# A recommendation tower with field-pair products: head weights first, paced kernel loads, 16 gather cells and four quarters

## The diff under test

The batch goes in four pieces of 256 samples. The gather buffer keeps its size but is cut into 16 cells of 256 samples, in place of 8 slots of 512. Every take of the first piece has one field pair; the last four shared one before. The head's weights are computed ahead of the first take, and their inputs are loaded right behind the ids. Each of the first kernel blocks but one is loaded only after the field pair before it has been gathered, and the rows of the head's inputs that are not needed early are loaded behind the seventeenth block.

```diff
@@ -18,7 +18,7 @@
 PAIR_ORDER = tuple(range(FPAIRS - 1, -1, -1))
 
 
-PIECES = ((0, 256), (256, 256), (512, 512))
+PIECES = ((0, 256), (256, 256), (512, 256), (768, 256))
 
 
 
@@ -49,7 +49,7 @@
 LOADS = len(PIECES) * LOADS_A_PIECE
 LOAD_COLS = UNITS_A_LOAD * P
 KERNEL_SLOTS = 8
-GATHER_SLOTS = 8
+GATHER_CELLS = 16
 BANK_PAIRS = 3
 BANK_COLS = 2 * HALF
 
@@ -114,15 +114,29 @@
 
 
 
+
 GATHERS = [(piece, m) for piece in range(len(PIECES)) for m in PAIR_ORDER]
-EARLY_PAIRS = 12
 TAKES = []
 for _piece, (_, _width) in enumerate(PIECES):
     _at = 0
     while _at < FPAIRS:
-        _count = 1 if _piece == 0 and _at < EARLY_PAIRS else BANK_COLS // _width
+        _count = 1 if _piece == 0 else BANK_COLS // _width
         TAKES.append((_piece, sorted(PAIR_ORDER[_at:_at + _count])))
         _at += _count
+GATHER_COLS = 2 * P
+GATHER_CELL, GATHER_BEFORE, GATHERED_TILES = [], [], []
+_next, _holder, _tiles = 0, [None] * GATHER_CELLS, [0] * GATHER_CELLS
+for _n, (_piece, _m) in enumerate(GATHERS):
+    _count = PIECES[_piece][1] // GATHER_COLS
+    GATHER_CELL.append(_next)
+
+    GATHER_BEFORE.append([_holder[c] for c in range(_next, _next + _count) if _holder[c] is not None])
+
+    _tiles[_next] += 2 * (PIECES[_piece][1] // P)
+    GATHERED_TILES.append(_tiles[_next])
+    for _c in range(_next, _next + _count):
+        _holder[_c] = _n
+    _next = (_next + _count) % GATHER_CELLS
 TAKE_OF_PAIR = {(piece, m): k for k, (piece, pairs) in enumerate(TAKES) for m in pairs}
 
 
@@ -137,8 +151,8 @@
         TAKES_BEFORE_SUMS.setdefault(max(k for k in REDUCE_AFTER if k < _first), []).append(_k)
 
 
-FILLS = [("take", 0), ("weights", 0), ("weights", 1)]
-FILL_OF_STEP, FILL_OF_TAKE = [], {0: 0}
+FILLS = [("weights", 0), ("weights", 1), ("take", 0)]
+FILL_OF_STEP, FILL_OF_TAKE = [], {0: 2}
 for _k in range(len(STEPS)):
     for _take in TAKES_BEFORE_STEP.get(_k, []):
         FILL_OF_TAKE[_take] = len(FILLS)
@@ -196,7 +210,7 @@
             return ctx.enter_context(nc.semaphore(name))
 
         ids_sb = sb("ids_sb", [P, B_TILES * FIELDS], i32)
-        gathered = sb("gathered", [P, GATHER_SLOTS, HALF // P, P])
+        gathered = sb("gathered", [P, GATHER_CELLS * GATHER_COLS // P, P])
         fields = sb("fields", [P, FPAIRS, BATCH])
         kernels = sb("kernels", [P, KERNEL_SLOTS, LOAD_COLS])
         products = sb("products", [P, CELLS * CELL])
@@ -231,7 +245,7 @@
         selector_zeroed = sem("selector_zeroed")
         selector_ready = sem("selector_ready")
         kernel_loaded = [sem(f"kernel_loaded{i}") for i in range(KERNEL_SLOTS)]
-        pair_gathered = [sem(f"pair_gathered{i}") for i in range(GATHER_SLOTS)]
+        pair_gathered = [sem(f"pair_gathered{i}") for i in range(GATHER_CELLS)]
         filled = sem("filled")
         take_copied = sem("take_copied")
         head_weights_ready = sem("head_weights_ready")
@@ -294,37 +308,42 @@
                 sp.dma_start(dst, src[0:Z_DIM, :].rearrange("(t p) c -> p t c", p=P)
                              ).then_inc(head_inputs_loaded, 16)
 
+            def load_head_rows():
+                sp.wait_ge(sums_zeroed, 1)
+                for s in range(4):
+                    row = 32 * s + 2 * LAST_POSITIONS
+                    sp.dma_start(sums[row:row + DENSE_ROWS, ROW_TILES - 1, :],
+                                 dense_t[DENSE_ROWS * s:DENSE_ROWS * (s + 1), :]).then_inc(dense_loaded, 16)
+                sp.dma_start(b_top2_sb[:, :], b_top2).then_inc(weights_loaded, 16)
+                sp.dma_start(w_top3_sb[:, :], w_top3).then_inc(weights_loaded, 16)
+                sp.dma_start(w_top2_sb[:, :, :], w_top2.rearrange("(t p) c -> p t c", p=P)
+                             ).then_inc(weights_loaded, 16)
+
+                sp.wait_ge(head_weights_ready, 2)
+                for s in range(4):
+                    row = 32 * s + 2 * LAST_POSITIONS
+                    sp.dma_start(w_head[row:row + DENSE_ROWS, ROW_TILES - 1, :],
+                                 w_top1[Z_DIM + DENSE_ROWS * s:Z_DIM + DENSE_ROWS * (s + 1), :]
+                                 ).then_inc(weights_loaded, 16)
+
             sp.dma_start(ids_sb[:, :], ids).then_inc(ids_loaded, 16)
+            load_head_input(w_top1, w_top1_sb)
+            load_head_input(w_rows, w_rows_sb)
             sp.dma_start(b_rec_sb[:, :], b_rec).then_inc(head_inputs_loaded, 16)
             sp.dma_start(b_top1_sb[:, :], b_top1).then_inc(head_inputs_loaded, 16)
-            load_head_input(w_top1, w_top1_sb)
-            load_head_input(w_rows, w_rows_sb)
             sp.dma_start(identity_sb[:, :], identity).then_inc(identity_loaded, 16)
-            for load in range(KERNEL_SLOTS):
+            load_kernels(0)
+            for load in range(1, KERNEL_SLOTS):
+
+                sp.wait_ge(pair_gathered[GATHER_CELL[load - 1]], 16 * GATHERED_TILES[load - 1])
                 load_kernels(load)
-
-            sp.wait_ge(sums_zeroed, 1)
-            for s in range(4):
-                row = 32 * s + 2 * LAST_POSITIONS
-                sp.dma_start(sums[row:row + DENSE_ROWS, ROW_TILES - 1, :],
-                             dense_t[DENSE_ROWS * s:DENSE_ROWS * (s + 1), :]).then_inc(dense_loaded, 16)
-            sp.dma_start(b_top2_sb[:, :], b_top2).then_inc(weights_loaded, 16)
-            sp.dma_start(w_top3_sb[:, :], w_top3).then_inc(weights_loaded, 16)
-            sp.dma_start(w_top2_sb[:, :, :], w_top2.rearrange("(t p) c -> p t c", p=P)
-                         ).then_inc(weights_loaded, 16)
-
-
-            sp.wait_ge(head_weights_ready, 2)
-            for s in range(4):
-                row = 32 * s + 2 * LAST_POSITIONS
-                sp.dma_start(w_head[row:row + DENSE_ROWS, ROW_TILES - 1, :],
-                             w_top1[Z_DIM + DENSE_ROWS * s:Z_DIM + DENSE_ROWS * (s + 1), :]
-                             ).then_inc(weights_loaded, 16)
 
             for load in range(KERNEL_SLOTS, LOADS):
 
                 sp.wait_ge(filled, FILL_OF_STEP[last_step_of_load(load - KERNEL_SLOTS)] + 1)
                 load_kernels(load)
+                if load == 2 * KERNEL_SLOTS:
+                    load_head_rows()
             stored = out.rearrange("b o -> o b")
             sp.wait_ge(first_y_ready, 1)
             sp.dma_start(stored[:, half_columns(0)], y_row[:, half_columns(0)]).then_inc(y_stored, 16)
@@ -336,19 +355,19 @@
         def _(pool):
             pool.wait_ge(ids_loaded, 16)
             for n, (piece, m) in enumerate(GATHERS):
-                slot = n % GATHER_SLOTS
-                if n >= GATHER_SLOTS:
-
-                    pool.wait_ge(filled, FILL_OF_TAKE[TAKE_OF_PAIR[GATHERS[n - GATHER_SLOTS]]] + 1)
                 first, width = PIECES[piece]
+                cell = GATHER_CELL[n]
+                if GATHER_BEFORE[n]:
+
+                    pool.wait_ge(filled, max(FILL_OF_TAKE[TAKE_OF_PAIR[GATHERS[old]]] for old in GATHER_BEFORE[n]) + 1)
                 for odd in range(2):
                     field = 2 * m + odd
                     for t in range(width // P):
                         column = (first // P + t) * FIELDS + field
                         nc.gpsimd.indirect_dma_start(
-                            gathered[:, slot, t, EMB * odd:EMB * (odd + 1)], None, tables[field],
+                            gathered[:, GATHER_COLS // P * cell + t, EMB * odd:EMB * (odd + 1)], None, tables[field],
                             bass.IndirectOffsetOnAxis(ap=ids_sb[:, column:column + 1], axis=0),
-                        ).then_inc(pair_gathered[slot], 16)
+                        ).then_inc(pair_gathered[cell], 16)
 
         @block.scalar
         def _(act):
@@ -371,9 +390,9 @@
                 nc.scalar.activation(sums[:, g // POSITIONS, columns_of(piece)], sums_bank(piece, g // POSITIONS),
                                      ACT.Copy).then_inc(sums_copied, 1)
 
+            copy_weights(0, 0)
+            copy_weights(1, 1)
             copy_take(0)
-            copy_weights(0, 1)
-            copy_weights(1, 2)
             for k in range(len(STEPS)):
                 for take in TAKES_BEFORE_STEP.get(k, []) + TAKES_BEFORE_SUMS.get(k, []):
                     copy_take(take)
@@ -500,7 +519,6 @@
                     pe.wait_ge(head_copied, HEAD_COPIED[FILLS[before][1]])
 
             def make_head_bias():
-                pe.wait_ge(head_inputs_loaded, 16 * 4)
                 for t in range(H1_TILES):
                     for part in range(2):
                         last = matmul(row_sums[:, 0, t:t + 1], w_top1_sb[:, part, P * t:P * (t + 1)],
@@ -523,14 +541,12 @@
                 wait_bank_pair(fill)
                 for m in reversed(pairs):
                     n = GATHERS.index((piece, m))
-                    slot = n % GATHER_SLOTS
-
-                    rows = sum(PIECES[p][1] for p, _ in GATHERS[slot:n + 1:GATHER_SLOTS])
-                    pe.wait_ge(pair_gathered[slot], 16 * 2 * (rows // P))
+                    cell = GATHER_CELL[n]
```

(10 more changed lines are left out.)

## What the kernel has to compute

```python
e = jnp.stack([tbl_0[ids[:, 0]], ..., tbl_31[ids[:, 31]]], axis=1)   # 1024 x 32 x 64
rows, cols = np.triu_indices(32, k=1)
pij = jnp.einsum('bpe,dpe,bpd->bp', e[:, rows, :], kernel, e[:, cols, :])   # kernel 64 x 496 x 64
z = pij @ W.T + b                                                     # W 256 x 496
h = jnp.concatenate([z, dense_ctx], axis=1)                           # 256 + 16
h = jnp.maximum(h @ W_top1 + b_top1, 0.0)                             # 512
h = jnp.maximum(h @ W_top2 + b_top2, 0.0)                             # 256
y = h @ W_top3                                                        # 1024 x 1
```

## Where the time went without the edit

| what | us |
|---|---|
| time, median of 3 (range) | 461.46 (460.73 to 462.01) |
| profiled execution: its own time, its span | 459.14, 457.2 |
| TensorE matmul busy | 430.1 (94% of the span) |
| L627 unit products, all; those at 512 columns; so those at 256 | 244.5; 120.0; 124.5 |
| L553 sums over partitions, all; those at 512 columns; so those at 256 | 120.3; 59.6; 60.7 |
| VectorE busy | 303.4 (66%) |
| GpSimd busy, 256 gathers | 241.9 (53%) |
| chain that ended last: TensorE, GpSimd, issue, DMA | 76%, 15%, 5%, 2% |
| first matmul; the 16 matmuls of the head weights | at 13.24; 16.96 to 26.45 |

### Profiler output for the unedited kernel

One profiled execution on the slowest core, in us unless ns is written; L12 is line 12 of the kernel. 1 busy time (PEld: TensorE's weight loads), 2 busy tenths in 40 slices (PEclk: granted clock), 3 DMA queues, 4 the chain that ended last, 5 costly groups with the idle time before them and its releaser, 6 DMA issues.

```text
span 457.2 us, 7737 instructions
## 1 busy us (share of the span) xinstructions
PE 430.1 (94%) x3312; PEld 222.1 (49%) x3312; DVE 303.4 (66%) x286; ACT 34.3 (8%) x55; POOL 241.9 (53%) x260
## 2 busy tenths in 40 slices
PE   0887999799999999999999999999999999999997
PEld 0545566577667767676633333333333333334443
DVE  0037566588878787888778878878788788870000
ACT  1020010000010000000100000000100000001213
POOL 5777777777567777777777777777400000000000
PEclk9999899999999999999999999999999999999999
DMA  7524343344434444445432222322211100000000
GB/s 260 127 52 120 77 115 99 84 124 127 121 98 121 107 129 109 123 119 128 113 72 73 72 50 72 77 71 75 61 47 51 42 23 1 1 0 0 1 0 0
DMA packets 24053, 35.94 MB, mean 79 GB/s; under 512 B 6322, under 2 KB 7090, under 8 KB 24020
## 3 DMA queue, kind: packets, MB, share of 16 engines
q1 hardware_dynamic: 15828, 27.05, 19.8%
q0 software_dynamic: 8192, 8.40, 9.9%
HBM read 35.43 MB, written 0.00 MB: 78 GB/s over the span
## 4 chain that ended last, share of the span: by engine, by line
PE 76%; POOL 15%; issue 5%; DMA 2%; DVE 1%; ACT 0%; DVEq 0%
PE banks L627 42%; PE row_sums L553 22%; POOL gathered L348 15%; PE banks L576 6%; PE banks L587 3%; PE banks L532 3%; DMA gathered<-in_tbl,ids_sb 2%; DMA ids_sb<-in_ids 0%; DVE products L461 0%; PE banks L599 0%; DVE products L467 0%; DVE products L469 0%; ACT fields L394 0%; DVEq L188 0%; DVE fields L478 0%
## 5 line engine op out<-in xcount | busy, mean ns | idle before, releaser
L348 POOL DMA_INDIRECT gathered<-in_tbl,ids_sb x256 | 241.7, 944 | 84.1 <-issue 75.0
L627 PE MATMUL banks<-fields,kernels 64*128 64x256 f32 (+1 forms) x1536 | 244.5, 460 | 4.5 <-DVE products L461 2.4
L627 PEld LDWEIGHTS banks<-fields,kernels 64*128 64x128 f32 x1536 | 140.4, 187 | 105.7 <-DVE products L455 40.7
L455 DVE TENSOR_TENSOR products<-banks,fields 128x1024 f32<-128x1024 f32 (+1 forms) x128 | 144.4, 1183 | 35.9 <-PE banks L627 35.9
L461 DVE TENSOR_TENSOR products<-banks,fields 128x1024 f32<-128x1024 f32 x116 | 134.8, 1215 | 50.0 <-PE banks L627 49.9
L553 PE MATMUL row_sums<-products,selector 128*32 128x256 f32 (+1 forms) x1488 | 120.3, 456 | 0.0
L553 PEld LDWEIGHTS row_sums<-products,selector 128*32 128x32 f32 x1488 | 42.1, 110 | 64.9 <-issue 32.0
L532 PE MATMUL banks<-identity_sb,gathered 128*128 128x128 f32 x128 | 19.9, 286 | 19.5 <-DMA gathered<-in_tbl,ids_sb 19.5
L363 ACT ACTIVATE fields<-banks 128x1024 f32<-128x1024 f32 (+1 forms) x25 | 17.8, 717 | 245.3 <-PE banks L532 245.3
L532 PEld LDWEIGHTS banks<-identity_sb,gathered 128*128 128x128 f32 x128 | 13.7, 142 | 31.4 <-issue 16.4
L576 PE MATMUL banks<-sums,w_head 128*128 128x512 f32 x64 | 27.9, 594 | 0.0
(11 more groups left out here) (18 smaller groups left out, 21.9 us busy)
## 6 DMA issues: line engine op xcount, KB each, us to landing
kernels<-in_kernel_stream SPq DMA_DIRECT2D x96, 256.0 KB, 2.7
gathered<-in_tbl,ids_sb POOLq DMA_INDIRECT x256
fields<-in_w_top SPq DMA_DIRECT2D x1, 512.0 KB, 3.7
fields<-in_w_rows SPq DMA_DIRECT2D x1, 512.0 KB, 4.6
w_top_sb<-in_w_top SPq DMA_DIRECT2D x1, 512.0 KB
ids_sb<-in_ids SPq DMA_DIRECT2D x1, 128.0 KB, 2.1
identity_sb<-in_identity SPq DMA_DIRECT2D x1, 64.0 KB, 4.2
sums<-in_dense_t SPq DMA_DIRECT2D x4, 16.0 KB
```

Source lines behind the costliest of these rows:

```text
L348: nc.gpsimd.indirect_dma_start(gathered[:, slot, t, EMB * odd:EMB * (odd + 1)], None, tables[field], bass.IndirectOffsetOnAxis(ap=ids_sb[: ...
L455: nc.vector.tensor_tensor(made, inner[:, 0, :, :], second, ALU.mult).then_inc(product_ready, 1)
L627: last = matmul(bank_pair(FILL_OF_STEP[k])[:, chunk, width * i:width * (i + 1)], kernels[rows, load % KERNEL_SLOTS, at:at + P], fields[row ...
```

## Timing with the edit

The kernel needs nearly the same time, 0.35% less.

The changed kernel takes 460.22 us (median of 20 runs, 458.07 to 461.07); the kernel before, beside it, 460.94 us (20 runs). The ratio is 0.9965, with a 95% interval of 0.9952 to 0.9979: 0.35% faster, or 1.6 us. It goes by the means, 459.57 and 461.16 us; the medians lie only 0.72 us apart, because the 20 times fall into two groups, nine from 458.07 to 458.56 us and eleven from 460.20 to 461.07 us. The profiled execution, 460.73 us with a span of 458.9 us, is of the upper group, while the one of the kernel before (459.14 us) lay under all 20 of its timed runs. So the two traces show where work stands, but their spans are not to be subtracted.

What follows compares the result with a forecast made beforehand. TensorE was taken to bound the kernel almost throughout, with GpSimd's gather chain ahead only in the first quarter of the batch. The terms -2.8 - 1.4 - 0.9 + 2.5 = -2.6 us gave 458.9 us, range 454.5 to 463 us.

Steps and rivals of the forecast that it cites:

- The wait for the last four pairs: First quarter, 70 to 100 us: pairs taken singly feed TensorE earlier; of 3.29 us idle, 2.8 us counted as gained.
- The landing of the eighth pair: First quarter's gathers: spreading the early kernel loads may shorten the 3.36 us landing towards 2.44 us, about 0.9 us gained.
- The run ahead of 16 cells: After the change of piece: smaller cells let gathers run further ahead, ending idle of 0.29 + 1.07 us; 1.4 us gained.
- The narrow form: Second half of the batch: products and sums at 256 columns instead of 512, charged 2.5 us of a 5.6 us difference.
- The head's weights first: Before the eighth pair: earlier head weights fill idle time only, since TensorE had caught up with the gathers; counted as nothing.
- The sum: Whole kernel: -2.8 - 1.4 - 0.9 + 2.5 = -2.6 us, forecast as 458.9 us.
- The feared way to the other side: Narrow form costs its full 5.6 us, sparser start stretches first pairs' work: about 464 us; slower overall had chance 0.18.

## Looking back

### Why the prediction came out right, and where its sum was off

**The main cause.** The kernel is 0.35% faster because the last four field pairs of the first quarter of the batch are now transposed one by one, as each arrives, where TensorE stood until the sixteenth pair had landed at 84.4 us. With that alone put into the kernel before, it took 457.57 us against 460.77 us beside it, ratio 0.9938 (0.9915 to 0.9961), or 2.9 us; with that alone taken out of the changed kernel it took 462.38 us, ratio 1.0023. The rest of the change gave some of this back.

**The wait for the last four pairs.** The prediction counted 2.8 us for it, as idle time that comes back; 2.9 us was measured, and the agreement is partly luck. Singles do not return the whole wait: the kernel before with the singles alone reached the end of the first quarter at 135.78 us, only 1.81 us ahead of the trace in which TensorE had stood for 2.78 us (137.59 us). Single takes bring waits of their own, such as the 0.6 us on VectorE in 100 to 140 us, where there had been none. What the prediction did not see is that the wait can cost a second time. In another execution of the kernel before, which ended the first quarter at 139.14 us, TensorE waited 1.10 and 3.18 us for the last two pairs, the granted clock was 0.72 in the 6 us behind, and 32 sums took 3.47 instead of 1.93 us; with the four pairs put together again in the changed kernel it fell to 0.54, and they took 3.64 us. Against that execution the singles gain 3.36 us. The trace that the prediction rested on (459.14 us, against a median of 460.94) is one with a single wait of 2.78 us, behind which the clock did not fall. The Trainium skill, "TensorE: Matmul & The Clock Gate", the part on the HAM clock gate, says that the array runs at 1.2 or 2.4 GHz according to how busy it has lately been; the traces agree, with 32 sums in 3.47 and 3.64 us behind the long waits and 1.93 us elsewhere.

**The landing of the eighth pair.** This is the step that failed. The prediction took 0.9 us off, because pacing the early kernel loads would take traffic from the gathers and bring the eighth pair's landing from 3.36 towards 2.44 us. The pacing moved the traffic onto the landing instead: the eighth block waits for the seventh pair, until 39.2 us, most blocks behind it in the queue have nothing left to wait for by then, and five were issued between 40 and 48 us, where the DMA engines moved 223 GB/s in place of 93 before. The eighth pair's last gather then took 4.39 us to land instead of 3.36, TensorE waited 3.76 us, and the clock was 0.79 in 44 to 52 us. With the burst held back until that pair was there, the landing took 2.39 us, the clock stayed at 1.00, the first quarter ended 3.03 us earlier, and the kernel took 457.71 us, ratio 0.9925. With the pacing undone it took 457.73 us, ratio 0.9941. So a gain of 0.9 us was in truth a cost of 1.1 us by the ratios of the whole change with and without pacing. That traffic lengthens the landing was read rightly; what was missed is where the paced loads go. The burst does not do the same in every execution: in the one trace of the changed kernel with the last four pairs together, five blocks were issued in those 8 us too, yet the eighth pair's transposes began 3.61 us after its last gather was issued (4.52 us in the changed kernel, 3.49 us before it), and the clock stayed at 1.00. The Trainium skill, "DMA: Bandwidth & Descriptors", section "Queues, rings and completion order", says that a DMA engine takes turns between the queues that have work; the landing of 4.39 us beside the burst, against 2.39 us without it, agrees with that.

**The run ahead of 16 cells.** Counted as 1.4 us, it measured 1.0: with the second half put back as one piece of 512 samples, the stretch from the first quarter's sums to the last took 286.63 us against 287.60 before the change, and the idle time in 260 to 300 us fell from 1.07 to 0.29 us.

**The narrow form.** It was charged at 2.5 us. By busy time that is what it took: two products of 256 columns took 4.0 ns more than one of 512, two sums 0.9 ns more, over 512 products and 496 sums. The quarters as a whole cost a little less, 2.05 us: the traces with them and with the second half as one piece of 512 stand at 138.25 us together and at 426.93 and 424.88 us at the end. With the quarters the idle time in 230 to 300 us fell from 0.59 to 0.15 us, which is the difference. So of the 5.6 us by which the first half was dearer than the second, more than half was not the narrow form's. On balance the quarters were a loss.

**The head's weights first.** Counted as nothing, because TensorE catches up with the gathers before the eighth pair. They started at 7.83 instead of 16.96 us, yet TensorE was again waiting at the eighth pair, at 46.38 us instead of 45.48. From that pair's transposes to the end of the first quarter 90.24 us passed both in the kernel before with the singles alone, head's weights late (45.54 to 135.78 us), and in the changed kernel without pacing, head's weights first (44.81 to 135.05 us). So their place does not reach past that pair. Whether the new order of the loads at the start moves the landing itself was not tried alone.

**The sum.** With the measured sizes, -2.9 - 1.0 + 2.05 + 1.1 = -0.75 us (-1.2 us with the quarters at the 1.6 us of the ratios), against -1.6 us measured and -2.6 us forecast. The missing part is within what the intervals of two ratios allow (0.6 us and more each); it is not assigned. The time of 460.22 us lay in the range, 1.3 us above the forecast. The direction came out right because the wait for the last four pairs outweighed the rest, in spite of a term with the wrong sign. The feared way to the other side, a narrow form at its full 5.6 us with a sparser start that stretches the first work (464 us, which lay outside the prediction's own range), was there in its second half only: work did run at the lower clock in the sparse start, at 0.50 in 20 to 30 us, but those microseconds were spent waiting for gathers anyway.

**The two groups of times.** Nine of 20 runs of the changed kernel lie near 458.3 us and eleven near 460.6 us. Holding back the burst left five runs of five under 458.3 us, so the late landing and the clock behind it are the likely divide. In the kernel before with the singles alone, where three of eight runs lay near 459.5 us and five at 457.85 us or less, the mean granted clock goes with the time: 0.995 or 0.996 in the three, 0.999 or 1.000 in the five. In the changed kernel the clocks of the two groups overlap (0.981 to 0.993 and 0.984 to 0.989). No run of the lower group was traced, and without pacing two of six runs still lay near 459.7 us, so what decides it from run to run stays open.

### What to carry to other kernels

When work opens up as inputs arrive, take each input as it lands: a take that waits for a group pins all that follows to the last member, and a gain ahead of such a pin is lost there (here a lead of 1.8 us was only waited away). A pacing of transfers has to be checked for what it lets go at the end; look for the burst, and for whose landing it falls on. And a wait of TensorE is to be priced with the slower clock behind it, from more than one execution: a single profile may be the one in which the clock did not fall.

### What was not expected of the hardware

A wait of about 3 us can cost more than itself, and not in every execution: behind one wait of 2.78 us the clock stayed at 1.00 in 84 to 90 us, behind waits of 1.10 and 3.18 us it was 0.72, and behind 0.90 and 3.15 us (the changed kernel with its last four pairs together) 0.54, with 32 sums in 1.93, 3.47 and 3.64 us. The length of the wait did not decide it alone: at the eighth pair the clock in 44 to 52 us was 0.79 behind a wait of 2.16 us in one execution of the kernel before, and 1.00 behind 2.27 us in another. A gather issued every 1.25 us by GpSimd did not slow beside a burst of kernel loads (944 ns each before, 945 ns in the changed kernel), but its landing did, from 2.39 us without the burst to 4.39 us within it.
